# Attention's stages of a sorted mixture-of-experts kernel at other places in the static order

**Profiler page.** One profiled execution on the slowest core, in us unless ns is written; L12 is line 12 of the kernel. 1 busy time (PEld: TensorE's weight loads), 2 busy tenths in 40 slices (PEclk: granted clock), 3 DMA queues, 4 the chain that ended last, 5 costly groups with the idle time before them and its releaser, 6 DMA issues.

```text
span 660.9 us, 9612 instructions
## 1 busy us (share of the span) xinstructions
PE 572.9 (87%) x2779; PEld 461.6 (70%) x2779; DVE 334.2 (51%) x1023; ACT 293.9 (44%) x626; POOL 300.6 (45%) x356
## 2 busy tenths in 40 slices
PE   1979899999999799969686889889969999999965
PEld 1869688888886678645545566667857887778853
DVE  4364632111152866776787859583763113342563
ACT  4553443555556445553333234334515555555400
POOL 4147777400175234024545777610157505752770
PEclk9999999999999998987586879969979999999996
DMA  9999636755595332102111222221345756987643
GB/s 286 378 338 326 198 109 213 233 161 155 154 255 169 104 96 65 49 24 63 34 48 48 80 88 80 87 76 27 99 135 185 241 162 202 282 260 235 203 139 117
DMA packets 85073, 102.56 MB, mean 155 GB/s; under 512 B 8160, under 2 KB 76576, under 8 KB 85024
## 3 DMA queue, kind: packets, MB, share of 16 engines
q1 hardware_dynamic: 50528, 47.00, 24.0%
q0 software_dynamic: 12288, 33.57, 16.1%
q10 hardware_dynamic: 22208, 21.37, 9.4%
HBM read 47.38 MB, written 54.53 MB: 154 GB/s over the span
## 4 chain that ended last, share of the span: by engine, by line
PE 61%; DVE 18%; DMA 5%; issue 5%; POOL 4%; ACT 4%; SPq 1%; POOLq 0%; ACTq 0%; DVEq 0%
PE g_ps L515 22%; PE side L515 20%; PE y_ps L515 10%; PE t_ps L518 4%; POOL g_sb L1044 3%; PE side L518 3%; DMA hb<-slots_in 2%; ACT xn L752 2%; PE a_ps L518 2%; DVE qk_sb L960 1%; DVE stats L848 1%; DVE x_all L833 1%; DVE x_all L924 1%; DMA sw_d<-L_ffn_sw_down 1%; DMA g_sb<-slots_out,slot 1%
## 5 line engine op out<-in xcount | busy, mean ns | idle before, releaser
L1044 POOL DMA_INDIRECT g_sb<-slots_out,slot x128 | 128.7, 1006 | 131.5 <-issue 130.6
L515 PE MATMUL g_ps<-w_all,hT 128*128 x652 | 158.8, 387 | 3.8 <-ACT hT L713 3.6
L1029 POOL DMA_INDIRECT slots_in<-xn,slot x128 | 128.5, 1004 | 61.9 <-issue 37.5
L822 DVE TENSOR_TENSOR prod<-prod,g_ps 128x256 f32<-128x256 f32 x116 | 47.9, 413 | 211.0 <-ACT prod L725 211.0
L515 PEld LDWEIGHTS g_ps<-w_all,hT 128*128 128x128 f32 x652 | 119.8, 193 | 23.4 <-issue 10.0
L725 ACT ACTIVATE prod<-g_ps 128x256 f32<-128x256 f32 x116 | 43.9, 379 | 118.4 <-PE g_ps L515 118.4
L515 PE MATMUL y_ps<-w_all,aT 128*128 x326 | 86.3, 387 | 0.0
L713 ACT ACTIVATE hT<-t_ps 128x512 f32<-128x512 f32 x84 | 48.6, 584 | 52.2 <-ACT y_sb L740 27.2
L515 PE MATMUL side<-hA,qk_w 128*128 128x512 f32 x128 | 62.2, 631 | 2.5 <-ACT hA L777 1.8
L740 ACT ACTIVATE y_sb<-y_ps 128x512 f32<-128x512 f32 x84 | 49.1, 585 | 33.5 <-PE y_ps L515 32.8
L752 ACT ACTIVATE xn<-x_all,scl 128x256 f32<-128x256 f32 x96 | 49.8, 589 | 29.7 <-POOL scl L1018 29.3
(11 more groups left out here) (101 smaller groups left out, 766.8 us busy)
## 6 DMA issues: line engine op xcount, KB each, us to landing
hb<-slots_in SPq DMA_DIRECT2D x79, 256.0 KB, 3.1
slots_out<-y_sb ACTq DMA_DIRECT2D x79, 256.0 KB, 3.6
slots_in<-nrm SPq DMA_DIRECT2D x2, 4992.0 KB, 20.0
x_all<-L_attn_x SPq DMA_DIRECT2D x8, 512.0 KB, 6.6
out<-x_all SPq DMA_DIRECT2D x8, 512.0 KB, 3.5
slots_in<-xn,slot POOLq DMA_INDIRECT x128, 2.7
g_sb<-slots_out,slot POOLq DMA_INDIRECT x128, 3.4
slots_in<-nrm SPq DMA_DIRECT2D x1, 1920.0 KB, 28.0
```

The source lines that it names most:

```text
L515: return nc.tensor.matmul(dst, a, b, start=start, stop=stop, skip_group_check=True)
L822: V.tensor_tensor(prod[:, q % PROD_RING, 0:n], prod[:, q % PROD_RING, 0:n], up, ALU.mult).then_inc(mul_done, 1)
L1029: G.indirect_dma_start(out=slots_in[part], out_offset=bass.IndirectOffsetOnAxis(ap=slot[:, s, c, t:t + 1], axis=0), in_=xn[:, tile_of(s, t ...
L1044: G.indirect_dma_start(out=g_sb[:, r, c], out_offset=None, in_=slots_out[part], in_offset=bass.IndirectOffsetOnAxis(ap=slot[:, s, c, t:t + ...
```

**Starting point.**

- median of 3 runs: 670.69 us (665.42 to 672.04)
- profiled execution, its span: 662.72 us, 660.9 us
- TensorE busy: 572.9 us (87%)
- VectorE, ScalarE, GpSimd busy: 334.2, 293.9, 300.6 us
- mean granted TensorE clock: 0.928 of full speed
- chain that ended last: PE 61%, DVE 18%, DMA 5%, issue 5%

**Reference program.**

```python
x = x + 0.5 * ffn(layernorm(x))
x = x + attn(layernorm(x))
x = x + 0.5 * ffn(layernorm(x))

def attn(x):                        # 16 heads of 16
    q, kv = x @ W_q.T, x @ W_kv.T   # (B, S, H, 16)
    qf, kvf = fft(q), fft(kv)       # along the 16
    qf, kvf = qf / norm(qf), kvf / norm(kvf)
    kvf = cumsum(kvf, axis=1)       # along the sequence
    return ifft(qf * kvf).real.reshape(B, S, D) @ W_o.T

def ffn(x):                         # rmsnorm; 8 experts of width 128, top 2, and a shared one
    h = rmsnorm(x) * w
    probs = softmax(h @ router_w)   # top 2, shares rescaled to 1
    moe = sum over the two experts of share * (silu(h @ w_gate) * (h @ w_up)) @ w_down
    return moe + (silu(h @ sw_gate) * (h @ sw_up)) @ sw_down
```

**Patch.** Only the numbers of `STAGES` change, the places of a group's stages; `STEP` stays 15. Their order in a group is the same. A group now spans 45 thirds instead of 32, so that three groups are under way. `slots` derives the number of rows without a pair from the last stage: sequence 0 begins at third 127, and its last stage moves from third 204 to 217, which makes 17 such rows instead of 13; all that follows moves with it.

```diff
-STAGES = (("stat", "A", 0), ("scale", "A", 2), ("apply", "A", 3), ("turn", None, 5), ("q", None, 7), ("qadd", None, 9),
-          ("k", None, 10), ("kadd", None, 12), ("sq", None, 13), ("inv", None, 17), ("spread", None, 19),
-          ("conv", None, 21), ("cross", None, 21), ("join", None, 22), ("wo", None, 24),
-          ("stat", 2, 25), ("scale", 2, 27), ("apply", 2, 28), ("turnN", 2, 30), ("logit", 2, 32))
+STAGES = (("stat", "A", 0), ("scale", "A", 2), ("apply", "A", 3), ("turn", None, 5), ("q", None, 12),
+          ("qadd", None, 14), ("k", None, 14), ("kadd", None, 16), ("sq", None, 18), ("inv", None, 23),
+          ("spread", None, 25), ("conv", None, 26), ("cross", None, 26), ("join", None, 27), ("wo", None, 32),
+          ("stat", 2, 33), ("scale", 2, 38), ("apply", 2, 39), ("turnN", 2, 42), ("logit", 2, 45))
```

**Effect.** Run time went down by 2.7%.

The kernel with the new places takes 646.25 us (median, 645.14 to 651.75) against 668.06 us for the kernel before in all runs beside it: a ratio of 0.973, 95% interval 0.968 to 0.978, or about 18 us less by that ratio (the medians lie 22 us apart). The profiled execution took 647.23 us, its span is 645.3 us (before: 662.72 and 660.9).

A forecast was written before the change was run, and what follows sets the result against it. The prediction took nothing as saturated and handovers between engines as the lone groups' loss. Lone stretch +6 us, time given back beside pairs -14, gaps closed there -4: -12 us, giving 659 us, range 643 to 677.

The forecast's parts named there:

- three terms: Whole kernel: lone stretch +6 us, time given back beside pairs -14 us, gaps closed there -4 us; sum -12 us.
- A lone group falls from 33 to about 27 us, close to its VectorE work: Attention with no expert pair beside it: one group falls from 33 to about 27 us, its VectorE work being about 25.
- What a lone group loses to handing over, and TensorE's waits of 9.4 and 6.8 us as the loss to save: Lone groups: time beyond engine work is handovers; TensorE waits 9.4 us for the sum of squares, 6.8 for normalized rows.
- the other part that the prediction had noted, 26 us of TensorE that would be some 18 at full clock: Lone groups: TensorE's work takes about 26 us per group at the granted clock, some 18 us at full clock.
- The longer groups lengthen the lone stretch by 6 us: Attention without pairs: 3.4 groups at 27 us, 92 us, instead of 2.6 at 33 us, 86 us; 6 us more.
- The stretches with pairs give back 14 us, and 4 us of gaps close there: Attention beside pairs: 0.8 group moved out saves 0.8 x 18 = 14 us of TensorE; 4 us of gaps close.
- Four more rows without a pair are a price: Rows without pairs grow from 13 to 17, so 2.6 lone groups become 3.4; the lone stretch is 6 us longer.
- The rival named, 680 us: Lone groups stay near 32 us through VectorE's in-order queue and low clock; about 680 us; chance of slower 0.21.

**Why the prediction was right, and which of its terms were off.**

Forecast were 659 us (643 to 677), 12 us less than 670.69; measured were 646.25 us against 668.06, 18 us less by the ratio. The direction held, and so did the pace of a lone group. But its three terms were +6, -14 and -4 us, and the same stretches measured +16 and -38 us, with +6 us at the end that had no term: in the profiled spans -16 us against -12. That the sum came out near is in part luck, since the misses have opposite signs.

**The main cause.** The kernel is faster because the new places put stages of different groups next to each other in such a way that TensorE has longer stretches without a wait and runs more of its matmuls at the high granted clock. From the begin of attention to the last routing the time fell from 307 to 285 us; 15.8 us of this are TensorE's busy time for almost the same matmuls, 6.2 us its idle time. In a lone group, beside which no expert pair stands, nearly all of it is busy time: 25.9 us before, 21.7 and 20.3 us after, at a mean granted clock of 0.66, then 0.74 and 0.81, with 7.2 us idle before and 6.6 and 7.5 after. That the clock is higher because the waits lie elsewhere is a reading of these rows; no run changed the clock alone.

Two stages moved one at a time show that the places carry the gain. With the output product three thirds earlier, ahead of another group's k, and everything else as after the change, the kernel takes 684.6 us, 38 us more than with the change and 2.9% more than the kernel before. TensorE then waits in a lone group 2.08 us for the joined product and 3.67 us for the sum of squares, where after the change it waits 0.80 us. With the turn of the rows put back next to q it takes 658.5 us, 10 to 12 us more. Neither place is a gain by itself: in the kernel before the product also stood ahead of k, and the wait for the sum of squares was 1.96 us, for the logits then came behind the norms' matmuls; and the kernel with only the stages from the output product on at new distances, where the product does stand between k and the norms' matmuls, took 688.6 us. The Trainium skill, in "Perfetto Trace Analysis", section Optimization Strategy, advises to take the gaps of the engine in question, find what blocks each, and make those dependencies start sooner or end faster; here what was changed is the work that stands in the gaps, and it was worth 38 us and 10 to 12 us for one stage moved.

**A lone group falls from 33 to about 27 us, close to its VectorE work: right.** It took 28.3 and 27.8 us. VectorE was busy 25.4 and 24.6 us of it, before 24.0 of 33.0, so what is left to gain there is small.

**What a lone group loses to handing over, and TensorE's waits of 9.4 and 6.8 us as the loss to save: this step missed.** Those two waits became 2.4 and 7.8 us, but one of 10.6 us for the inverse norms came in, and TensorE's idle time in a lone group stayed where it was (7.2 us, then 6.6 and 7.5). The 5 us came from the other part that the prediction had noted, 26 us of TensorE that would be some 18 at full clock, and for which its sum had no term in these groups. In the whole trace TensorE's busy time fell by 11.6 us with the same matmuls and its idle time by 4 us. How a wait costs clock the runs show only in part. After a wait of 3.67 us the 16 norm matmuls ran at a granted clock of 0.50 (1.2 GHz) and took 3.62 us; after one of 0.80 us they ran at 0.98 and took 1.94 us; in the kernel before, after 1.96 us, they ran once at 0.57 and once at full clock. The Trainium skill, in "TensorE: Matmul & The Clock Gate", section HAM oscillation, describes a kernel in which TensorE falls back to half clock in each long wait for a load, so that the matmuls behind it start slow; the row behind 3.67 us agrees, and those behind 1.96 us go either way.

**The longer groups lengthen the lone stretch by 6 us: mis-sized.** It grew by 16 us, from 92 to 108. The forecast took 2.6 groups at 33 us, 86 us, and 3.4 at 27, 92 us. A pace of 28 instead of 27 us makes 3 us of the difference, and the wait for the routing counts, 5.1 us instead of 3.4, makes 2 us; the other 5 us stay open.

**The stretches with pairs give back 14 us, and 4 us of gaps close there: mis-sized, by a factor of two.** They shrank by 16 and 22 us, 38 us together. TensorE's busy time in them fell by 26.4 us, where 14 had been counted: 57 matmuls fewer, and a clock that rose from 0.96 to 1.00 and from 0.91 to 0.96. Its idle time fell by 11.6 us (5.2 to 0.7 and 17.6 to 10.5), where 4 had been counted. The better order helps beside the pairs as much as alone.

**Four more rows without a pair are a price: right in the old order, not separable in the new one.** With the old places, four more such rows behind the shared pairs made the kernel 1.0% slower, about 7 us. With the new places and four rows fewer it took 657.6 us, 10 to 11 us slower than with them, because the routed pairs then overtook their scatters and TensorE stood 20.4 us for one load. It was still 1.2% faster than the kernel before, with as many rows. The rows also are the lead that the routing needs.

**The rival named, 680 us, where VectorE's order keeps delaying TensorE and a lone group stays near 32 us: it did not come, but it was near.** The output product moved by three thirds gives 684.6 us, with a lone group of 33.8 us. Each half of the change by itself gives it too: the stages from q to the join alone took 677.2 us, TensorE waiting 22.4 us for the join, and those from the output product on alone took 688.6 us, with 15.4 us of waits for the inverse norms.

**Not foreseen and left open:** the end, behind the last routing, grew from 155 to 161 us; TensorE was idle 19.1 us there before and 20.2 after, but busy 5 us longer at a clock of 0.92 instead of 0.96. No run isolated it.

**What to carry to other kernels.**

In a static order over engines that each work in sequence, more distance between dependent stages did not pay by itself here; what counted is which independent work the waiting engine has between two dependent steps, at each hand-over. So lay out one period of TensorE with the other engine's durations beside it before changing places, and change all places together: here half a change was worse than none. A layout that also sets the lead of a transfer has to be checked against that transfer when it is shortened.

**What the runs showed that had not been expected.**

- One stage of 3.7 us of TensorE per group, moved by three thirds in a list of the same length, cost 38 us in 646 (5.8%), more than twice what the whole change gains (2.7%).
- The two halves cost 1.7% and 3.2% by themselves and gain 2.7% together.
- TensorE was idle as long in a lone group after the change as before (6.6 and 7.5 us against 7.2), and the group was 5 us shorter: the same matmuls took 20.3 to 21.7 us instead of 25.9.
- Idle time of TensorE can be paid twice: 3.67 us of waiting, and 1.7 us more for the 16 matmuls behind it (3.62 against 1.94 us). Behind 1.96 us the same matmuls took 3.2 us in one group and 1.97 in the next.
